# Gram products per sample on quarters of TensorE's columns, in a DLRM tower on one core

## The diff under test

Each sample gets a product of its own, 26 rows by 26 columns, and the four samples of a pack write to PSUM partitions that start at 0, 32, 64 and 96, so that each uses one quarter of TensorE's columns. `gram` holds just these blocks, and each of the two tiles of a group has a place of its own. The separate features of the last tile are gone, and the last tile's products are made the same way. Some pieces of start and end stand in another order: the splits of late tables and the first one-hots of group 1, the second layer of group 6 with its scaling (now on VectorE), and the queues that carry the last blocks.

```diff
@@ -47,15 +47,13 @@
 
 
 
-
 PACK = 4
 GMM = TILE // PACK
 CHUNK = 8
 CHUNKS = GMM // CHUNK
 PAIR_G = FEATURES - 1
-GRAM_M = PACK * PAIR_G
 ROWS = 32
-LAST_M = (PACK - 1) * ROWS + PAIR_G
+GRAM_ROWS = (PACK - 1) * ROWS + PAIR_G
 PER_GRAM = CHUNK * 128 // GCOLS
 
 ONEHOTS_AT = [sum(ONEHOTS[:q]) for q in range(GROUPS + 1)]
@@ -154,10 +152,8 @@
         ids_by_table = sb("ids_by_table", [128, N_ONEHOT, GCOLS], i32)
         emb = sb("emb", [128, EMB_SLOTS, PER_BANK, DIM])
         featT = sb("featT", [128, SLOTS * GMM, FEATURES, PACK])
-        gram_all = sb("gram", [GRAM_M, PACK * PAIR_G * GMM])
-        gram = gram_all[:, :].rearrange("p (j g k) -> p j g k", j=PACK, g=PAIR_G)
+        gram = sb("gram", [GRAM_ROWS, SLOTS, PAIR_G, GMM])
         with ExitStack() as ctx2:
-            feat_last = under("feat_last", [128, TILE, ROWS])
             last_gram = under("last_gram", [PAIR_G, PAIR_G, TILE])
         table_high = sb("table_high", [OH_PARTS, N_ONEHOT, OH_ROWS * DIM], fp32r)
         table_raw, table_low = over("table", [OH_PARTS, N_ONEHOT, OH_ROWS * DIM])
@@ -270,8 +262,6 @@
             n = batch_at(q, b, i)
             k = BATCH_SIZES[n]
             src = ps_t[n % 2][:, 0:k * TILE]
-            if (q, b) == (LAST, 1):
-                return last_features(1 + i * PER_BANK, k), src.rearrange("d (f s) -> d f s", f=k)
             return features(1 + i * PER_BANK, k, b), src.rearrange("d (f m j) -> d f m j", f=k, j=PACK)
 
         def tile_cols(b):
@@ -279,17 +269,18 @@
 
         def gram_copy(b, c):
             n = b * CHUNKS + c
-            src = ps_g[n % 2][0:GRAM_M, :, 0:GRAM_M].rearrange("p k (g j) -> p j g k", j=PACK)
-            return gram[:, :, :, c * CHUNK:(c + 1) * CHUNK], src
+            src = ps_g[n % 2][0:GRAM_ROWS, :, 0:PAIR_G].rearrange("p k g -> p g k")
+            return gram[:, b, :, c * CHUNK:(c + 1) * CHUNK], src
 
         def last_gram_copy(c, s):
             at = s * GMM + c * CHUNK
-            src = ps_g[c % 2][s * ROWS:s * ROWS + PAIR_G, :, s * PAIR_G:(s + 1) * PAIR_G]
+            src = ps_g[c % 2][s * ROWS:s * ROWS + PAIR_G, :, 0:PAIR_G]
             return last_gram[:, :, at:at + CHUNK], src.rearrange("f k g -> f g k")
 
         def stored_block(q, b, j):
 
-            return scratch[q % 2, :, :, b * TILE + j * GMM:b * TILE + (j + 1) * GMM], gram[j:GRAM_M:PACK, j, :, :]
+            at = b * TILE + j * GMM
+            return scratch[q % 2, :, :, at:at + GMM], gram[j * ROWS:j * ROWS + PAIR_G, b, :, :]
 
         def packed_block(q, cols, f, kt, row):
 
@@ -359,8 +350,7 @@
                 if q > 1:
 
                     sp.wait_ge(x1_packed, 16 * N_MOVES * (q - 1))
-
-                for j in range(PACK // 2 if (q, b) == (0, 0) else PACK):
+                for j in range(PACK):
                     sp.dma_start(*stored_block(q, b, j)).then_inc(gram_stored[b], 16)
 
             def pack_x1(q):
@@ -401,8 +391,8 @@
             sp.wait_ge(last_gram_copied[0], CHUNKS)
             sp.wait_ge(last_gram_copied[1], CHUNKS)
 
-            for kt in range(PAIR_KT):
-                sp.dma_start(*last_block(*KT_BLOCKS[kt][0])).then_inc(last_x1_packed[1][kt], 16)
+            for kt, move in ((0, KT_BLOCKS[0][1]), (0, KT_BLOCKS[0][2]), (1, KT_BLOCKS[1][1]), (2, KT_BLOCKS[2][2])):
+                sp.dma_start(*last_block(*move)).then_inc(last_x1_packed[1][kt], 16)
 
             sp.wait_ge(y_copied, LAST)
             sp.dma_start(out_v, y[:, :]).then_inc(out_stored, 16)
@@ -440,9 +430,8 @@
 
             pool.wait_ge(last_gram_copied[0], CHUNKS)
             pool.wait_ge(last_gram_copied[1], CHUNKS)
-            pool.dma_start(*last_block(*KT_BLOCKS[0][1])).then_inc(last_x1_pool[0], 16)
             for kt in range(PAIR_KT):
-                pool.dma_start(*last_block(*KT_BLOCKS[kt][2])).then_inc(last_x1_pool[kt], 16)
+                pool.dma_start(*last_block(*KT_BLOCKS[kt][0])).then_inc(last_x1_pool[kt], 16)
 
         @block.tensor
         def _(pe):
@@ -511,8 +500,6 @@
                 if b == 0:
                     pe.wait_ge(dense_copied, q + 1)
                     pe.wait_ge(products_copied, COPIES_AT[q + 1])
-                elif q == LAST:
-                    pe.wait_ge(last_features_made, 3)
 
             def keep_busy(n, buffer=1):
 
@@ -522,17 +509,21 @@
                 for _ in range(n):
                     nc.tensor.matmul(ps_g[buffer][:, CHUNK - 1, :], ident[:, :], ident[:, :], start=True, stop=True)
 
+            def gram_products(buffer, first):
+
+                for k in range(CHUNK):
+                    for j in range(PACK):
+                        last = nc.tensor.matmul(ps_g[buffer][j * ROWS:j * ROWS + PAIR_G, k, 0:PAIR_G],
+                                                featT[:, first + k, 0:PAIR_G, j], featT[:, first + k, 1:FEATURES, j],
+                                                start=True, stop=True)
+                return last
+
             def gram_chunk(q, b, c):
                 n = b * CHUNKS + c
                 if n >= 2:
 
                     pe.wait_ge(gram_copied, SLOTS * CHUNKS * q + n - 1)
-                for k in range(CHUNK):
-                    m = b * GMM + c * CHUNK + k
-                    last = nc.tensor.matmul(ps_g[n % 2][0:GRAM_M, k, 0:GRAM_M],
-                                            featT[:, m, 0:PAIR_G, :].rearrange("d f j -> d (f j)"),
-                                            featT[:, m, 1:FEATURES, :], start=True, stop=True)
-                last.then_inc(gram_made, 1)
+                gram_products(n % 2, b * GMM + c * CHUNK).then_inc(gram_made, 1)
 
             def last_gram_chunk(c):
                 if c >= 2:
@@ -540,12 +531,7 @@
                     pe.wait_ge(last_gram_copied[1], c - 1)
                 else:
                     pe.wait_ge(gram_copied, SLOTS * CHUNKS * LAST + CHUNKS + c - 1)
-                for k in range(CHUNK):
-                    s = (c * CHUNK + k) * PACK
-                    rows = feat_last[:, s:s + PACK, :].rearrange("d s f -> d (s f)")[:, 0:LAST_M]
-                    last = nc.tensor.matmul(ps_g[c % 2][0:LAST_M, k, 0:GRAM_M], rows,
-                                            feat_last[:, s:s + PACK, 1:FEATURES], start=True, stop=True)
-                last.then_inc(gram_made, 1)
+                gram_products(c % 2, GMM + c * CHUNK).then_inc(gram_made, 1)
 
             def split_products(out, w_high, w_low, x_high, x_low, first, final):
                 nc.tensor.matmul(out, w_high, x_high, start=first, stop=False)
@@ -644,7 +630,6 @@
             keep_busy(6, 0)
             pe.wait_ge(onehot_made, 1)
             spread_ids(2)
-            keep_busy(2, 0)
             for q in range(LAST):
                 first_tile(q)
                 if q > 0:
@@ -793,42 +778,39 @@
                 if ONEHOT_BUFS + 1 + i < N_ONEHOT:
                     make_onehot(0, ONEHOT_BUFS + 1 + i)
 
-            for q in range(GROUPS):
-                if q == 0:
-
-                    nc.vector.tensor_copy(ps_rows, row_id_int[:, :]).then_inc(rows_placed, 1)
-                    split_late_table(0)
-                    split_late_table(1)
-                else:
-                    for i in range(ONEHOT_BUFS, ONEHOTS[q]):
-                        make_onehot(q, i)
-                        if q == 1 and i - ONEHOT_BUFS < len(WEIGHT_PARTS) - 1:
-                            split_weights(i - ONEHOT_BUFS)
-                if q == LAST:
-
-                    dve.wait_ge(onehot_used, ONEHOTS_AT[GROUPS])
-                    nc.vector.memset(feat_last[:, :, FEATURES:ROWS], 0.0).then_inc(last_features_made, 1)
+
+            nc.vector.tensor_copy(ps_rows, row_id_int[:, :]).then_inc(rows_placed, 1)
+            make_onehot(1, 0)
+            copy_transposes(0, 0)
+            split_late_table(0)
+            make_onehot(1, 1)
+            split_late_table(1)
+            for i in range(1, len(BATCHES[0])):
+                copy_transposes(0, i)
+            split_late_table(2)
+            make_onehot(1, 2)
+            split_late_table(3)
+            split_dense(0)
+
+            for q in range(1, GROUPS):
+                for i in range(ONEHOT_BUFS, ONEHOTS[q]):
+                    make_onehot(q, i)
+                    if q == 1 and i - ONEHOT_BUFS < len(WEIGHT_PARTS) - 1:
+                        split_weights(i - ONEHOT_BUFS)
                 copy_transposes(q, 0)
-                if q == 0:
-                    split_late_table(2)
-                elif q == 1:
+                if q == 1:
                     split_weights(len(WEIGHT_PARTS) - 1)
-                if q > 0:
-                    split_x1(q - 1)
+                split_x1(q - 1)
                 copy_transposes(q, 1)
                 if q == LAST:
                     continue
                 for m in range(M1):
-                    if q > 0:
-                        split_h1(q - 1, m)
+                    split_h1(q - 1, m)
                     if 2 + m < len(BATCHES[q]):
                         copy_transposes(q, 2 + m)
```

(73 more changed lines are left out.)

## The computation

```python
# 2048 samples; 26 tables of 128-wide rows, dense features of width 128
e = jnp.stack([tbl_0[ids[:, 0]], ..., tbl_25[ids[:, 25]]], axis=1)     # 2048 x 26 x 128
combined = jnp.concatenate([dense[:, None, :], e], axis=1)             # 2048 x 27 x 128
interactions = jnp.einsum('bfd,bgd->bfg', combined, combined)
z = interactions[:, iu, ju]                                            # 351 pairs, upper triangle
h = jnp.concatenate([z, dense], axis=1)                                # 2048 x 479
h = jnp.maximum(h @ W_top1 + b_top1, 0.0)                              # 512
h = jnp.maximum(h @ W_top2 + b_top2, 0.0)                              # 256
y = h @ W_top3                                                         # 2048 x 1
```

## Where the time went without the edit

| | |
|---|---|
| time, median of 3 | 375.92 us (374.85 to 375.96) |
| time of the profiled execution | 375.91 us |
| its span | 374.0 us |
| TensorE matmul busy | 356.5 us (95%), 3150 records |
| TensorE weight loads busy | 348.6 us (93%) |
| VectorE busy | 240.9 us (64%) |
| ScalarE busy | 161.1 us (43%) |
| GpSimd busy | 256.1 us (68%) |
| chain that ended last | PE 85%, DVE 4%, DMA 4%, issue 3% |

### One profiled run, no edit

One profiled execution on the slowest core, in us unless ns is written; L12 is line 12 of the kernel. 1 busy time (PEld: TensorE's weight loads), 2 busy tenths in 40 slices (PEclk: granted clock), 3 DMA queues, 4 the chain that ended last, 5 costly groups with the idle time before them and its releaser, 6 DMA issues.

```text
span 374.0 us, 7605 instructions
## 1 busy us (share of the span) xinstructions
PE 356.5 (95%) x3150; PEld 348.6 (93%) x3150; DVE 240.9 (64%) x214; ACT 161.1 (43%) x277; POOL 256.1 (68%) x278
## 2 busy tenths in 40 slices
PE   6968798999999999999999999999999999999987
PEld 5857798889999999999999999999999999999976
DVE  7699349973499346981499336972499247964542
ACT  2667655546342344225253344335342335234532
POOL 5777777777774777757774777777777777777220
PEclk9999999999999999999999999999999999999999
DMA  7998543434542542425424642444534542432310
GB/s 195 252 250 243 187 87 90 103 97 156 106 83 77 195 89 70 97 68 184 98 67 89 198 86 72 93 127 143 108 75 101 187 88 70 98 89 58 56 22 4
DMA packets 59200, 42.63 MB, mean 114 GB/s; under 512 B 47403, under 2 KB 52255, under 8 KB 58271
## 3 DMA queue, kind: packets, MB, share of 16 engines
q1 hardware_dynamic: 48239, 24.36, 26.3%
q0 software_dynamic: 8752, 17.43, 17.5%
q10 hardware_dynamic: 2176, 0.36, 0.6%
HBM read 36.73 MB, written 5.20 MB: 112 GB/s over the span
## 4 chain that ended last, share of the span: by engine, by line
PE 85%; DVE 4%; DMA 4%; issue 3%; ACT 2%; SPq 2%; POOL 0%; ACTq 0%; POOLq 0%; DVEq 0%
PE ps_g L483 34%; PE ps_g L532 23%; PE ps_t L499 7%; PE ps_m L551 5%; PE ps_m L552 5%; PE ps_m L553 5%; DMA gram_dram<-gram 2%; DVE onehot L717 2%; PE ps_g L479 2%; PE ps_g L523 1%; PE ps_m L452 1%; SPq L399 1%; DMA x<-last_gram 1%; DVE w_low L772 1%; ACT gram L941 1%
## 5 line engine op out<-in xcount | busy, mean ns | idle before, releaser
L430 POOL DMA_INDIRECT emb<-in_tbl_dram,ids_all x264 | 251.1, 951 | 92.9 <-issue 77.7
L717 DVE TENSOR_TENSOR onehot<-ids_by_table,ps_m 128x2048 fp32r<-128x2048 int32 x66 | 147.2, 2281 | 16.3 <-ACT h L982 12.8
L483 PE MATMUL ps_g<-onehot,table_high 125*128 125x256 f32 x592 | 144.5, 285 | 6.1 <-issue 4.8
L483 PE MATMUL ps_g<-onehot,table_low 125*128 125x256 f32 x592 | 140.6, 280 | 0.0
L483 PEld LDWEIGHTS ps_g<-onehot,table_high 125*128 125x128 f32 x592 | 111.1, 188 | 8.3 <-issue 6.0
L483 PEld LDWEIGHTS ps_g<-onehot,table_low 125*128 125x128 f32 x592 | 111.7, 189 | 0.0
L532 PE MATMUL ps_g<-featT 128*104 128x104 f32 x960 | 91.0, 255 | 3.7 <-ACT featT L889 2.3
L532 PEld LDWEIGHTS ps_g<-featT 128*104 128x104 f32 x960 | 89.6, 172 | 4.7 <-issue 3.0
L941 ACT ACTIVATE gram<-ps_g 104x832 f32<-104x832 f32 x60 | 51.6, 863 | 39.7 <-PE ps_g L532 37.6
L889 ACT ACTIVATE featT<-ps_g 128x512 f32<-128x512 f32 (+1 forms) x40 | 22.9, 573 | 62.2 <-PE ps_g L483 62.2
L499 PE MATMUL ps_t<-ident,emb 128*128 128x128 f32 x264 | 40.8, 273 | 0.4 <-DVE featT L728 0.4
(11 more groups left out here) (83 smaller groups left out, 292.3 us busy)
## 6 DMA issues: line engine op xcount, KB each, us to landing
gram_dram<-gram SPq DMA_DIRECT2D x58, 84.5 KB
ids_by_table<-in_ids_t_dram SPq DMA_DIRECT2D x4, 1152.0 KB
table_raw<-in_tbl_dram SPq DMA_DIRECT2D x10, 448.0 KB
emb<-in_tbl_dram,ids_all POOLq DMA_INDIRECT x264
ids_by_table<-in_ids_t_dram SPq DMA_DIRECT2D x3, 1280.0 KB
w_raw<-in_W_top_dram SPq DMA_DIRECT2D x1, 1024.0 KB, 23.3
x<-in_dense_t_dram SPq DMA_DIRECT2D x7, 128.0 KB
x<-gram_dram SPq DMA_DIRECT2D x7, 78.0 KB
```

Source lines behind the costliest of these rows:

```text
L430: pool.indirect_dma_start(out=emb[:, slot, k, :], out_offset=None, in_=tables[GATHERED_TABLES[f]][:, :], in_offset=bass.IndirectOffsetOnAx ...
L483: last = nc.tensor.matmul(onehot_rows(q, i, 1), part[:, table, dims], rows[:, k, :], start=(k == 0 and part is table_high), stop=(k == OH_ ...
L717: nc.vector.tensor_tensor(onehot[:, n % ONEHOT_BUFS, :, :], ids_at.unsqueeze(1).to_broadcast(shape), rows_at.unsqueeze(2).to_broadcast(sha ...
```

## Expected

The prediction took TensorE to bound the kernel only just, with GpSimd's gathers close beside it. It summed 375.9 - 8 (Gram products, limited by gathers) - 2 (tail) = 366 us, range 359 to 397 us.

## On the chip

Slower: a run takes 2.7% more time than it did.

The changed kernel takes 385.38 us (median of 4 runs, 384.64 to 386.81) against 375.38 us for the kernel before in the same series (374.81 to 375.96): the ratio is 1.0272, with a 95% interval of 1.0242 to 1.0302. It is 10 us slower. The profiled execution took 386.81 us, its span is 385.0 us, and its mean granted clock is 0.96.

What follows compares the result with a forecast made beforehand.

Steps and rivals of the forecast that it cites:

- The price of a record: TensorE's Gram products: a 26-column record pair takes an estimated 27 ns one after the other, 17 ns if four quarters overlap.
- The step that failed: Gram products on TensorE: with overlapping quarters a tile takes 4.4 us, 1.6 us less, about 25 us over 16 tiles.
- the gathers cap the gain: GpSimd's gathers: they can end at most 13.4 us sooner, whatever TensorE saves; 8 us of gain counted.
- ScalarE's copies: ScalarE's copy shrinks from 832 to 208 elements per partition, removing most of the third chunk's wait; ScalarE is not the bound.
- The tail: Behind the last gather: separate feature copies go and the last tile's products get shorter, by about 2 us.
- The rival for slower: Gram products on TensorE: four short products do not overlap, 27 ns per record, 375.9 + 14 = 390 us; chance of slower 0.39.

## Afterwards

### Why the prediction was wrong

The kernel was to become 9.9 us faster (366 us) and became 10 us slower (385.4 us against 375.4 us). The main cause: TensorE's short Gram products run out of instructions. A tile's products are 256 matmul records, each with its weight load, and they pass in 17.0 ns each (167 in 2.84 us). Their instructions do not come so fast, and TensorE stood idle ahead of these products for 28.1 us with nothing to wait for. Behind some of these gaps the granted clock fell to its lower level, which made matmuls that nobody changed 14.5 us longer.

**The price of a record: right, in part by luck.** The prediction put a record at 27 ns if the four quarters of the columns do not overlap and at 17 ns if they do, and held the overlap for likelier. It is 17.0 ns; but the 17 was worked out from no row, so that it fits so closely is luck. That the quarters do overlap is shown by the run that used two of them: 26.8 ns for a record. Busy time of the Gram products fell by 30.2 us (from 98.0 to 67.8 us, last tile included).

**The step that failed: that a tile of 256 records then takes 4.4 us, 1.6 us less than before.** With its gaps a tile took 6.1 us on average, (67.8 + 29.3) / 16, only 0.3 us less than before, (98.0 + 3.7) / 16. The step reckoned with the engine alone and not with what feeds it. The instruction queue moved 25 blocks before (0.41 MB) and 49 after (0.80 MB), about 16 KB each; with 3150 and 6218 record pairs that is one block for 126 or 127 pairs. Before, 127 pairs lasted at least 127 x 95 ns = 12 us; now they are gone in 2.2 us. Twice two gaps follow each other within a tile, and both times exactly 128 records run between them: from 56.13 us, with the next at 59.58 us, and from 305.99 us, with the next at 309.99 us. That is 128 pairs in 3.45 and in 4.00 us, 27 and 31 ns each. I take that as the pace of the supply in a burst; it is an estimate from these two stretches. The Trainium skill says, in "Runtime: NRT & Kernel Launch", section Terms, that an engine's instruction memory is "refilled in 16 KiB blocks"; the sizes in this trace agree.

**That the products are not slow in themselves** is shown by three runs. With useless long matmuls between the chunks, 47.7 us of work in 96 more records, the same short products ran with 2.5 us of issue idle, and the kernel took 392.7 us, only 7.3 us more. With half of the products left out issue idle was 2.4 us, and the time 365.7 us; there each record also took 27 ns instead of 17 ns, so number and pace changed together. With the same instructions in another order, the first tile's chunks between blocks of layer 1, issue idle at the Gram line was 14.6 us and the time 379.1 us. What the profile does not show is the level of the instruction buffer itself; that it runs dry is inferred from these runs, the block counts and the two stretches of 128. Why the instructions come no faster stays open. The DMA share was 0.32 at most in the gaps, but 0.86 in the burst ahead of one of them, and no run tells whether other transfers hold the blocks up.

**The clock: missing from the prediction.** The mean granted clock was 1.00 before and 0.96 after; since the lower level is half of the upper one, about 8% of 385 us, 31 us, went at 1.2 GHz. In one stretch behind a gap (135.83 to 139.24 us) it was 0.54, and layer matmuls started 0.22 us apart instead of 0.13 us. A gap did not always bring a fall: six low stretches followed the 18 gaps, and none followed the longest, of 2.42 us; what decides it was not found out. With the gaps filled it was 0.994, and the one-hot products, transposes and layer-1 lines together were back at 431.5 us, from 443.6 us (429.1 us in the kernel before). The fall needs no short products near it: with half of them left out, one came behind a 2.23 us wait for a gather. How much short products without a gap would lower it was not separated.

**The sum closes.** TensorE is idle 26.9 us more than before (44.4 us against 17.5 us, span less busy) and busy 15.9 us less, of which -30.2 us Gram and +14.5 us clock (the two give -15.7 us, 0.2 us is in smaller lines); +26.9 - 15.9 = +11.0 us, the difference of the spans. The added idle time alone gave back nearly all that the short records saved, and the low clock made the loss.

**That the gathers cap the gain: right in kind, and not reached.** The prediction said that the gathers could end at most 13.4 us sooner. In the changed kernel they ended 5.9 us later, since they waited 19.7 us for transposes. With half of the products left out, where TensorE is fast enough, the wait is 1.2 us, the last gather starts 10.6 us sooner than before (334.0 us) and the kernel is 9.7 us faster.

**ScalarE's copies: right, and of no weight.** The prediction had them shrink to a quarter of their elements, without effect on the time. One copy takes 344 ns instead of 863 ns and ScalarE is busy 127.6 us instead of 161.1 us, but TensorE had hardly waited for it: 1.5 us in all before.

**The tail: wrong sign.** I forecast 2 us less behind the last gather; it became 5.1 us longer, 34.5 us against 29.4 us. It holds gaps of its own (1.17 and 1.09 us ahead of Gram records) and, behind the 1.62 us wait for VectorE, low clock in the last layer-1 blocks (0.21 us from matmul to matmul, from 371.8 to about 374.9 us). With long products put back and all else kept it was 29.9 us, so the reordered pieces did not shorten it either.

**The other parts of the change are no cause of the loss.** With one 104 by 104 product per pack put back and all else kept, the kernel took 372.5 us, 2.9 us less than before the change; the short products alone therefore cost 12.9 us.

**The rival for slower had its price, 390 us, from the wrong place.** It held that four short products do not overlap and cost 27 ns each. They do overlap at 17.0 ns. It came near the measured 385 us by coincidence, and would have pointed to the wrong cure.

### What to carry to other kernels

Before many short matmuls replace few long ones, count instructions per microsecond and not only columns: here a block of code held 127 record pairs, in the stages read between 116 and 248 of them ran at 16 to 19 ns each before the first gap, and the pace between two gaps was 27 to 31 ns. Long matmuls between the short ones help: the same instructions interleaved with one layer gave back 6.3 us of the 10 us. That was not enough here (379.1 us against 375.4 us), and no run with all of the short products was faster than the kernel before. And an idle gap on TensorE can cost more than its length, since the clock behind it may be halved.

### What the runs showed of the hardware

Four quarters of TensorE's columns do work side by side: fp32 records of 26 by 26 passed at 17.0 ns, where one of 104 columns took 93 to 95 ns. With only two quarters in use a record took 26.8 ns (128 in 3.43 us). The Trainium skill, in "TensorEngine Tiling (Array Packing)", section Instruction Overhead, gives each matmul an overhead of about 60 cycles, which would be an estimated 25 ns at 2.4 GHz; the measured 17.0 ns is less, and the measurement decides.

A 432-column fp32 matmul with 128 weights kept TensorE busy for 0.99 us (47.7 us for 48 of them, in two records each), and the next product started 0.93 us after it had (130.48 to 131.41 us in the run with useless matmuls); I had put 0.72 us for it.
